# Chunked recurrence in two halves of the heads, with a first tile loaded in pieces and unread products on TensorE

## The diff under test

The recurrence is cut into two halves of the heads (h, two of the four groups each). Every tensor of a step is worked per half, with instructions half as wide, and the two halves are interleaved: while one half is in the second part of its DVE chain, the other is in the first. Each half has a PSUM bank for its state, its answer, its keys and its masked products; the products of keys and next keys now lie beside the answer in bQ, so that they wait for the answer's copy. u and ub are double-buffered; ub moves from DVE to POOL.

The first tile is loaded in pieces: its goals first, the first 2 steps (FIRST) of keys and queries on ACT's queue, the other 6 steps of the tile on SP's, its token-wise keys on POOL's queue after a zero fill that DVE does.

PE gets products of a zero tile (`still`) that nobody reads: 20 and 12 of 512 columns ahead of the first step, 22 and 6 of 384 in the first step, and one of 384 in each half step.

Cut to its core:

```diff
+            def load_goals(i):
...
             def load(i):
...
+                load_goals(i)
+                load_steps(i, slice(0, ST), in_KQ[f])
                 sp.wait_ge(cleared[f], 1)
...
-            load(0)
+            load_goals(0)
+            load_steps(0, slice(FIRST, ST), in_KQ[0])
             load(1)
...
         @block.gpsimd
         def _(pool):
             nc.gpsimd.memset(zero[:], 0.0).then_inc(s["zero"], 1)
-            nc.gpsimd.memset(kk[0][:], 0.0).then_inc(cleared[0], 1)
+            pool.wait_ge(cleared[0], 1)
+            for b in range(B):
+                for j in range(HG):
+                    pool.dma_start(*keys_of_head(0, b, j)).then_inc(s["keys0"], 16)
             nc.gpsimd.memset(kk[1][:], 0.0).then_inc(cleared[1], 1)
...
+            def by_sequence(n, h):
+                pool.wait_ge(done["u"][h], n + 1)
+                nc.gpsimd.tensor_tensor(ub[n % 2][:, heads(h)], u[n % 2][:, heads(h)].unsqueeze(2).to_broadcast([P, GH, B, DH]),
...
         @block.scalar
         def _(act):
+            for k in range(2):
+                for b in range(B):
+                    act.dma_start(*steps_of(0, k, b, slice(0, FIRST))).then_inc(s["first"], 16)
...
+            for n in range(STEPS):
+                for h in range(HALVES):
+                    if n + 1 < STEPS:
+                        deviation(n + 1, h)
+                        state(n + 1, h)
+                    result(n, h)
+                    if n + 2 < STEPS:
+                        next_keys(n + 1, h)
...
         @block.vector
         def _(dve):
+            nc.vector.memset(kk[0][:], 0.0).then_inc(cleared[0], 1)
+            dve.wait_ge(s["zero"], 1)
+            nc.vector.tensor_copy(still[:], zero[:]).then_inc(s["still"], 1)
...
+            def both(n, h, m, k):
+                to_goal(n, h)
+                rates(n, h)
+                along_keys(n, h)
+                masked(n, h)
+                along_summed(n, h)
...
+            first_of(0, 0)
             for n in range(STEPS):
...
+                both(n, 0, n, 1)
+                both(n, 1, n + 1, 0)
...
+            def unread(out, width, n):
+                for _ in range(n):
+                    pe.matmul(out[:, D - width:], still[:, 0:P], still[:, 0:width], start=False, stop=False, skip_group_check=True)
...
+            unread(bA[0], D, 20)
+            pe.wait_ge(s["first"], 16 * 4)
+            pe.wait_ge(in_te[0], 16 * 8)
+            unread(bA[0], D, 12)
+            for h in range(HALVES):
+                keys_times_state(0, h)
...
+                prepare(0, h)
+            keys_times_state(1, 0)
+            queries_times_state(0, 0)
             for n in range(STEPS):
...
+                for h in range(HALVES):
+                    if n == 0:
+                        unread(bS[1], D - GH * B * DH, 22 if h == 0 else 6)
+                    pe.wait_ge(done["u"][h], n + 1)
+                    if n + 1 < STEPS:
+                        keys_corrected(n + 1, h)
+                        unread(bS[h], D - GH * B * DH, 1)
+                        state_updated(n, h)
+                    queries_corrected(n, h)
+                    m, k = n + h, 1 - h
+                    if m + 1 < STEPS:
+                        keys_times_state(m + 1, k)
+                    if m < STEPS:
+                        queries_times_state(m, k)
+                    if n + 1 < STEPS:
+                        prepare(n + 1, h)
```

More of the change, by code:

```diff
@@ L1356, in keys_times, with of, column, keys_times_state @@
-            def keys_times(out, n, other, made):
-                for g in range(G):
+            def of(h):
+                return range(h * GH, (h + 1) * GH)
+            def column(g, width):
+                return slice(g % GH * width, (g % GH + 1) * width)
+            def keys_times_state(n, h):
+                pe.wait_ge(done["S"][h], max(n, 1))
+                if n:
+                    pe.wait_ge(done["hat"][h], n)
+                for g in of(h):
+                    for b in range(B):
+                        last = pe.matmul(bH[h][half(b), column(g, DH)], keys(n, g, b), S[:, g, b, :],
+                                         start=(g == h * GH), stop=False, skip_group_check=True)
+                last.then_inc(done["KS"][h], 1)
@@ new lines, in queries_times_state @@
+            def queries_times_state(n, h):
+                if n + 1 < STEPS:
+                    pe.wait_ge(done["cross"][h], n + 1)
+                else:
+                    pe.wait_ge(done["qh"][h], n)
+                for g in of(h):
+                    for b in range(B):
+                        last = pe.matmul(bQ[h][half(b), column(g, DH)], queries(n, g, b), S[:, g, b, :],
+                                         start=(g == h * GH), stop=False, skip_group_check=True)
+                last.then_inc(done["QS"][h], 1)
@@ L1358, in keys_times @@
+            def keys_times(out, n, h, other, made):
+                for g in of(h):
                     for b in range(B):
[L1359 removed]
+                        last = pe.matmul(out[half(b), column(g, R64)], keys(n, g, b), other(g, b),
                                          start=True, stop=True, skip_group_check=True)
[L1361 to L1364 removed]
+                last.then_inc(done[made][h], 1)
@@ new lines, in prepare, with keys_corrected @@
+                keys_times(bA[h], n, h, lambda g, b: queries(n, g, b), "A")
+            def keys_corrected(n, h):
+                pe.wait_ge(done["cross"][h], n)
+                for g in of(h):
+                    for b in range(B):
+                        last = pe.matmul(bH[h][half(b), column(g, DH)], cross[half(b), g, :], u[(n - 1) % 2][half(b), g, :],
+                                         start=False, stop=True, skip_group_check=True)
+                last.then_inc(done["KH"][h], 1)
@@ new lines, in state_updated @@
+            def state_updated(n, h):
+                f, r = place(n)
+                if r == 0:
+                    pe.wait_ge(*keys_landed(n))
+                pe.wait_ge(done["ub"][h], n + 1)
+                for g in of(h):
+                    last = pe.matmul(bS[h][:, column(g, B * DH)], kk[f][:, r, g].rearrange("p j d -> p (j d)"),
+                                     ub[n % 2][:, g].rearrange("p b e -> p (b e)"), start=False, stop=False, skip_group_check=True)
+                last.then_inc(done["SU"][h], 1)
@@ new lines, in queries_corrected @@
+            def queries_corrected(n, h):
+                pe.wait_ge(done["am"][h], n + 1)
+                for g in of(h):
+                    for b in range(B):
+                        last = pe.matmul(bQ[h][half(b), column(g, DH)], am[half(b), g, :], u[n % 2][half(b), g, :],
+                                         start=False, stop=(g == (h + 1) * GH - 1), skip_group_check=True)
+                last.then_inc(done["AU"][h], 1)
+            def unread(out, width, n):
+                for _ in range(n):
+                    pe.matmul(out[:, D - width:], still[:, 0:P], still[:, 0:width], start=False, stop=False, skip_group_check=True)
```

309 lines of the change are left out of this document (164 added, 145 removed).

## The program it belongs to

```
def step(S, inp):                       # S: one 32 x 32 state for each sequence and head
    qi, ki, vi, ei = inp                # one chunk of 16 tokens
    kh = jnp.einsum('bchd,bhde->bche', ki, S)
    target = vi - ki
    mu = jnp.mean(kh, -1, keepdims=True)
    rstd = jax.lax.rsqrt(jnp.var(kh, -1, keepdims=True) + EPS)
    kh_hat = (kh - mu) * rstd
    g = w * kh_hat + b - target
    gw = g * w
    v_new = (gw - jnp.mean(gw, -1, keepdims=True) - kh_hat * jnp.mean(gw * kh_hat, -1, keepdims=True)) * rstd
    A = jnp.einsum('bchd,bshd->bhcs', qi, ki)
    A = jnp.where(tri, A, 0.0) * jnp.transpose(ei, (0, 2, 1))[:, :, None, :]
    qh = jnp.einsum('bchd,bhde->bche', qi, S) - jnp.einsum('bhcs,bshe->bche', A, v_new)
    o = qi + _ln(qh, w, b)
    S = S - jnp.einsum('bchd,bche->bhde', ki * ei[..., None], v_new)
    return (S, o)
```

## Where the time went without the edit

| | us |
|---|---|
| three runs | 2607.16, 2606.64, 2590.48 |
| median | 2606.64 |
| profiled execution, its own time | 2608.55 |
| its span | 2606.8 |
| the recurrence, from 798 to 1155 us | 357 |
| PE, DVE, ACT busy in the whole span | 2213.7, 1536.4, 1116.8 |

### Its profile

How to read it: one execution, slowest core, us unless ns; L and a number is a source line. 1 busy time by engine, 2 the same in 40 slices (tenths; PEclk the granted TensorE clock), 3 DMA queues, 4 the chain that set the end, 5 groups by cost and what they waited for, 6 DMA issues and landing times. The chain is left out here.

```text
span 2606.8 us, 59064 instructions
## 1 busy us (share of the span) xinstructions
PE 2213.7 (85%) x23684; PEld 1917.1 (74%) x23684; DVE 1536.4 (59%) x3549; ACT 1116.8 (43%) x2103; POOL 859.6 (33%) x666
## 2 busy tenths in 40 slices
PE   7999992999967999975679985999999999999920
PEld 6777772777747898963447765999998999999920
DVE  4545543566636877749947424565665566566658
ACT  4334432466652322224421113555555555555523
POOL 0000000122220000006300775665665566666621
PEclk9999995999987877758989997999999999999965
DMA  2110103355556646324320003423246524324147
GB/s 108 39 39 31 36 31 121 122 209 201 202 214 126 160 115 157 92 55 170 133 87 1 1 1 112 141 77 138 73 143 234 179 68 143 115 98 138 35 185 281
DMA packets 154572, 300.44 MB, mean 115 GB/s; under 512 B 67097, under 2 KB 93209, under 8 KB 139645
## 3 DMA queue, kind: packets, MB, share of 16 engines
q1 hardware_dynamic: 108285, 181.71, 21.8%
q0 software_dynamic: 44480, 115.41, 13.2%
q10 hardware_dynamic: 1616, 0.62, 0.1%
HBM read 296.72 MB, written 106.27 MB: 155 GB/s over the span
## 5 line engine op out<-in xcount | busy, mean ns | idle before, releaser
L91 PE MATMUL bank<-routed_xh,routed_guh 128*128 128x256 f32 (+1 forms) x1536 | 438.7, 286 | 27.4 <-DVE routed_xl L2173 27.4
L92 PE MATMUL bank<-routed_xh,routed_gul 128*128 128x256 f32 (+1 forms) x1536 | 438.5, 285 | 0.0
L93 PE MATMUL bank<-routed_xl,routed_guh 128*128 128x256 f32 (+1 forms) x1536 | 436.4, 284 | 0.0
L2207 DVE TENSOR_TENSOR routed_gul<-routed_guf,routed_guh 128x2816 fp32r<-128x2816 f32 x64 | 198.0, 3094 | 251.1 <-ACT routed_guh L2150 251.1
L91 PEld LDWEIGHTS bank<-routed_xh,routed_guh 128*128 128x128 f32 (+1 forms) x1536 | 282.0, 184 | 34.3 <-issue 31.6
L2091 POOL DMA_INDIRECT routed_x<-mid_x,routed_xi x132 | 273.2, 2069 | 55.5 <-issue 53.0
L92 PEld LDWEIGHTS bank<-routed_xh,routed_gul 128*128 128x128 f32 (+1 forms) x1536 | 281.7, 183 | 2.1
L93 PEld LDWEIGHTS bank<-routed_xl,routed_guh 128*128 128x128 f32 (+1 forms) x1536 | 283.3, 184 | 0.0
L2100 POOL DMA_INDIRECT mid_y<-routed_y,routed_yi x132 | 138.9, 1052 | 248.7 <-ACT routed_y L2166 226.1
L2160 ACT CAST routed_ih<-routed_sil 128x256 fp32r<-128x256 f32 (+1 forms) x192 | 78.0, 406 | 242.4 <-DVE routed_sil L2212 242.4
L2150 ACT CAST routed_guh<-routed_guf 128x2816 fp32r<-128x2816 f32 x64 | 163.5, 2555 | 33.4 <-DMA routed_guf<-in_GU,routed_wi 28.8
(11 more groups left out here) (456 smaller groups left out, 5690.9 us busy)
## 6 DMA issues: line engine op xcount, KB each, us to landing
last_y<-mid_y SPq DMA_DIRECT2D x16, 1536.0 KB, 9.7
mid_ks<-ffn_kT SPq DMA_DIRECT2D x16, 1024.0 KB
mid_qs<-ffn_qT SPq DMA_DIRECT2D x16, 1024.0 KB
ttt_KQ<-mid_ks SPq DMA_DIRECT2D x16, 1024.0 KB, 7.0
ttt_KQ<-mid_qs SPq DMA_DIRECT2D x16, 1024.0 KB, 12.5
mid_te<-ffn_te SPq DMA_DIRECT2D x16, 264.0 KB, 4.1
ttt_te<-mid_te SPq DMA_DIRECT2D x64, 66.0 KB, 6.5
gla_xT<-in_xT SPq DMA_DIRECT2D x16, 256.0 KB, 3.2
```

The lines of the kernel that those rows point to most:

```text
L91: pe.matmul(out, hi(c), whi(c), start=start and c == 0, stop=False, skip_group_check=True)
L92: pe.matmul(out, lo(c), whi(c), start=False, stop=False, skip_group_check=True)
L93: last = pe.matmul(out, hi(c), wlo(c), start=False, stop=stop and c == n - 1, skip_group_check=True)
L2207: nc.vector.tensor_tensor(gul[q][:].rearrange("p a c n -> p (a c n)"), guf[q][:], guh[q][:].bitcast(F32).rearrange("p a c n -> p (a c n)") ...
```

## Forecast, written ahead of the run

At full clock the chain through VectorE was taken to bound the recurrence step, at half clock PE. From 2608.55 us, 32 off for the half steps, 9 for the start and 1.9 for the profiled execution: 2566 us, range 2530 to 2620.

## On the chip

The edit saved 1.0% of the run time.

The changed kernel against the kernel before: ratio **0.9898 [0.9855, 0.994]**, so 1.0% faster, on executions from 2558.8 to 2573.9 us; 2566 us had been forecast. But that is half of the story. The ten executions are 2558.8, 2570.2, 2573.4, 2573.9, 2629.9, 2666.5, 2799.3, 2804.1, 2811.8 and 2813.5 us, median 2648.2, against 2584.8 to 2608.0 (median 2595.4) before: by the medians of all ten the change is 2.0% slower. The ratio can't be understood without this: it leaves out runs more than 1.5% above the fastest of the same kernel, here six of ten, and the experiments show that these are no disturbance of the chip but the kernel's own. (The kernel before, measured beside each of the experiments, never took more than 2629.4 us.)

What follows compares the result with a forecast made beforehand.

Steps and rivals of the forecast that it cites:

- The sum: Whole kernel: 128 half steps x 2.53 = 324 us against 356, 32 us less, and 9 from the start: 2566 us.
- Part 1: Start of the recurrence, loads in pieces: first state product near 790 instead of 798.94, a gain of 9 us (13 to 2).
- Part 2: VectorE's half step without ub: 15 narrower instructions, 2.38 us, or 4.76 a step against the old 4.87 at full clock.
- part 3: ub on POOL: about 0.46 us long, costing VectorE 0.15 us per half step (nothing to 0.46), so 2.53 us.
- Part 4: PE's half step: half of 4.06 plus unread product and 0.06, 2.27 us, under 2.53; 4.07 at half clock.
- Part 5: PE's clock over the recurrence: once full, stays full; waits of 0.8 us a step become 0.3 twice.
- third rival: Recurrence: clock lost in the first step and never back, half steps PE-bound at 4.07 us, 2763 us; chance 10%.
- Paying for ub in full: Rival: VectorE loses 0.46 us to POOL's ub in every half step, 2.84 us each; 2606 us, no change; chance 13%.
- Clock as before: Rival: unread products do not work, clock falls as often as now, for 17 of 64 steps; 2618 us; chance 13%.

Runs made afterwards that it cites:

- run 1: The change with four steps instead of two in the first piece of keys and queries; ratio 0.989, 2568.9 to 2758.0 us, two of six executions lost the clock.
- run 4: run 1 with ub moved back from POOL to VectorE, after v1; ratio 0.9921, 2581.6 to 2761.4 us.
- run 8: run 5 with keys loaded densely and put in their blocks by GpSimd, later tiles' loads in eleven turns; ratio 0.998, 2590.6 to 2776.7 us.
- run 9: run 8 without the unread product in each half step; ratio 1.0594, all executions lost the clock.
- run 5: The change with the first tile's rest loaded as two pieces and the second tile's loads issued after it landed; ratio 0.9867, 2564.1 to 2785.0 us.
- run 2: The kernel before with two unread products of 384 columns in each step; ratio 0.9974, nothing above 2608.0 us.
- run 11: run 5 with six later tiles' loads cut to one row, first step awaiting two tiles, 32 unread products ahead instead of 12; ratio 1.0013, 2602.0 to 2618.6 us.
- run 3: run 1 without the one unread product in each half step; ratio 0.9968, 2593.1, 2596.3, 2727.3 and 2728.9 us.
- run 12: run 10 with dense keys put in blocks by ScalarE, each group of loads issued when the one ahead landed; ratio 0.9908, 2561.1 to 2738.0 us.
- run 10: run 5 without unread products in the half steps, but eight of 384 columns at each tile's end; ratio 0.9975, 2580.5 to 2704.0 us.

## Looking back

### Why the prediction was right, and where it was wrong

**The sum** held for executions that keep the clock: 128 x 2.53 = 324 us forecast, 128 x 2.550 = 326 in run 1; 9 us at the start forecast, 30.5 - 23.1 = 7.4 measured. 2566 us against 2558.8 to 2573.9. A step of two halves, 5.10 us, is longer than the old 4.87 at full clock; what the good executions gain, they gain by keeping the clock through the stage. There is luck in this, twice. The 2.53 has the wrong engine behind it, as said below. And the profile that I summed from, 2608.55 us, is slower than all ten executions of the kernel before that stand beside the result (median 2595.4): forecast was a gain of 41 us, 1.6%, measured are some 26, 1.0%, and the lower starting point made up for the rest.

**Part 1, the start.** Near: counted from the stage's start, the first state product came where 791.5 would have been before (790 forecast). POOL's issues took 0.65 us each (5.19 / 8), near the low end of 0.545 to 2.2, so the keys were no bound. What was mis-sized is the cover of the 22 unread products: I put 3.9 us beside the vector chain, but u is done at 800.65 + 0.21 = 800.86 and the products run to 799.75 + 4.09 = 803.84, so about 3.0 us of them stand on the path.

**Part 2 and 3, VectorE and ub.** The step "VectorE bounds the half step at 2.38 + 0.15" failed. The 2.53 came out by coincidence: run 1 shows PE without a pause, and run 4 shows 2.548 us with ub on VectorE. VectorE's own work is nearer 2.28 us than 2.38, an estimate: the 2.55 of run 1 less the 0.27 by which s waits longer than its neighbours. POOL's price was about right (0.46 against 0.40). The loss of 0.15 did not occur: t takes 0.215 us in the mean of run 1 beside POOL's ub and 0.214 in run 4 without it. That was the end "nothing" of part 3, because t starts only 0.09 us before ub is over (953.00 against 953.09). That such a loss exists, run 8 shows: gw starts 0.20 us into a POOL product of 1.09 us and loses 0.76. The rule of the Trainium skill that part 3 quoted (SBUF — State Buffer, Who interferes with whom) agrees with that row. By the three cases, run 1, run 8 and the earlier trace rows, the size follows how much of POOL's instruction is still to come when VectorE's starts: 0.09 us left and nothing lost, 0.89 and 0.76, 1.25 and 1.1.

**Part 4, PE.** The step that failed: "half of 4.06 is 2.03, plus one unread product: 2.27". Measured 2.373 without and 2.550 with it. Groups cut in half do not take half: the correction takes 0.35 us start to start where half of 0.58 is 0.29, the queries' correction the same, the key products 0.59 where half of 0.98 is 0.49. With PE at 2.37 there is no wait for an unread product to lie in, so it costs 22.3 us in all. The wait for ScalarE's copy (L1321), which part 4 put below the bound, did not come in the change; 0.25 and 0.42 us of it came in runs 8 and 9, behind the blocked gw. The same sizing hides in the half clock: 4.07 forecast with the product, 4.41 measured (4.086 without).

**Part 5 and the third rival.** "Once full, stays full" failed. The rival of the lost clock had 10%; by their times it came about in four of ten executions from the start and in part in two more. Its mechanism, place and price were right in the one of them that has a trace: the other steps land late, PE stops for 4.05 us at the first tile, six unread products do not repair it. With 4.41 us in place of 4.07 its 2763 becomes 2763 + 128 x 0.34 = 2807; measured 2799 to 2814. What it lacked is the second road, PE's own instructions held up by a later tile's load, which run 5 shows without the first. The argument against it, that the clock came back before, did not carry over: the old body regains it (run 2, after 13.7 and 20.5 us), the new one does not within the stage.

**The other rivals.** Paying for ub in full: refuted by the rows of t and by run 4. Clock as before: no; in the profiles the changed body either keeps the clock or loses it until the stage ends.

What stays open: that it is the delay of queue 8 that stops PE inside a group rests on the times of its packets and on run 11; the profile itself shows no wait. Why some standstills leave the clock full is not shown, nor whether it is the unread product of each half step that holds the clock, as the better executions of run 3 suggest. Why spreading made all executions lose, where the unspread loads lose under half, was not settled. Nor is it shown how often run 12 would fall with the goals ahead.

### What to carry to other kernels

When an engine's work is cut into halves, price each half by itself, and ask which engine bounds afterwards before calling any filler hidden: on an engine without pauses, filler is paid in full (0.177 us a product in run 3). That does not make it useless: the best executions without it took 2593.1 us in run 3 against 2568.9 with it in run 1, and 2580.5 in run 10 against 2564.1 in run 5; only with the loads made small, in run 12, did one without it come lower (2561.1). Where executions of one program differ in the granted clock, one execution is no measurement: look at the clock of several, and at the microseconds before each fall. A burst of small DMAs stopped an engine here that waited for none of them; if a profile shows "issue" in the middle of a group, look at the DMA view of the same stretch.

### What the hardware showed that was not expected

- TensorE stood still for 0.75 to 2.77 us inside a group of products, without any wait in its program, while a tile's load held the DMA engines, and went on 1.25 to 2.08 us after the next 16 KB on queue 8; with the later loads cut away, none of 12 executions lost the clock.
- A standstill of 0.75 to 4.05 us was enough to lose the 2.4 GHz, though not each time: 1.59 us at 1080.8 in run 2 left it full, as did 0.56, 0.70 and 0.69 us in runs 1, 4 and 8. Waits of 0.42 us, one in each of five half steps, took it too (run 9). Busy 554.67 of 557.00 us, TensorE did not get it back; in run 10 it did within eight unread products of 384 columns in one go, 27.3 and 30.7 us after the falls.
- A VectorE product of 64 columns took 0.98 us instead of 0.22 beside a GpSimd product of 512; ScalarE's copies of the same data, 0.40 us each, disturbed nobody.
